# Opening loads of an eight-core low-rank-adapter kernel: smaller first blocks on two queues, row numbers on another queue, and an operand split moved ahead of the adapter columns

## The diff under test

The first slice (k = 0) of each operand is cut by columns into two blocks of 128 KB. X's two blocks go first on SyncE's queue, W's two blocks on ScalarE's. The row numbers are loaded from GpSimd's queue. ACT and DVE split the four blocks singly, and TensorE's first eight matmuls are ordered by row half and column half, each waiting for its blocks. The second group's left half of X is split before the first group's A columns, on ACT and on DVE, and the second group's A columns come after its W half.

```diff
-            sp.dma_start(ids_sb[:], ids).then_inc(ids_in, DMA)
-            for k in range(GC):
+            for c in range(2):
+                sp.dma_start(raw["X1"][:, 0, 0, c * SUB:(c + 1) * SUB], quarters[0, c]).then_inc(x_quarter_in[c], DMA)
+            for k in range(1, GC):
                 load_first(k)
@@ GpSimd
+            gp.dma_start(ids_sb[:], ids).then_inc(ids_in, DMA)
             gp.wait_ge(ids_in, DMA)
@@ ScalarE
                 for x_h in x_halves(g, h):
-                    wait_operand(product, "X", q, x_h)
-                    x_high(g, 2 * x_h, 2)
-                if h == 0 and product in H_PRODUCTS:
+                    if (g, x_h) != (1, 0):
+                        wait_operand(product, "X", q, x_h)
+                        x_high(g, 2 * x_h, 2)
+                if h == 0 and g != 1 and product in H_PRODUCTS:
                     a_high(g)
                 for w_h in w_halves(g, h):
                     wait_operand(product, "Y", q, w_h)
                     w_high(g, 2 * w_h, 2)
+                if h == 0 and g == 1:
+                    a_high(g)
@@
-            act.wait_ge(warm_cleared, 1)
+            for c in range(2):
+                act.dma_start(raw["Y1"][:, 0, 0, c * SUB:(c + 1) * SUB], quarters[1, c]).then_inc(w_quarter_in[c], DMA)
+            act.wait_ge(probe_cleared, 1)
             nc.scalar.activation(act_probe[:], h_stack[0:1, 0, 0:2].bitcast(f32), COPY)
-            for k in range(GC):
+            for c in range(2):
+                n = slice(c * SUB, (c + 1) * SUB)
+                act.wait_ge(x_quarter_in[c], DMA)
+                nc.scalar.activation(x_hi[:, 0, 0, n], raw["X1"][:, 0, 0, n],
+                                     COPY).then_inc((x_quarter_hi, x_hi_done)[c], 1)
+                act.wait_ge(w_quarter_in[c], DMA)
+                nc.scalar.activation(w_hi[:, 0, 0, c, AC:AC + SUB], raw["Y1"][:, 0, 0, n],
+                                     COPY).then_inc((w_quarter_hi, w_hi_done)[c], 1)
+            for k in range(1, GC):
                 act.wait_ge(first_in["X1", k], DMA)
                 x_high(0, k, 1)
                 act.wait_ge(first_in["Y1", k], DMA)
                 w_high(0, k, 1)
+            act.wait_ge(half_in["X1", 0], DMA)
+            x_high(1, 0, 2)
             a_high(0)
@@ VectorE (the splits of the blocks go likewise)
-            for k in range(GC):
+            for k in range(1, GC):
                 dve.wait_ge(x_hi_done, k + 1)
                 x_low(0, k, 1)
                 dve.wait_ge(w_hi_done, k + 1)
                 w_low(0, k, 1)
+            split_x(1, 0)
             a_low(0)
@@
-                    if u == (1 if s == group_of("P2", 1) else 0) and PRODUCTS[(s + 1) // GROUPS_OF] in H_PRODUCTS:
+                    a_unit = 1 if s in (0, group_of("P2", 1)) else 0
+                    if u == a_unit and PRODUCTS[(s + 1) // GROUPS_OF] in H_PRODUCTS:
                         a_low(s + 1)
@@ TensorE, first_group
-                for k in range(GC):
+                for x_part in range(2):
+                    pe.wait_ge((x_quarter_hi, x_hi_done)[x_part], 1)
+                    for c in range(2):
+                        pe.wait_ge((w_quarter_hi, w_hi_done)[c], 1)
+                        for r in range(2 * x_part, 2 * x_part + 2):
+                            plain(r, 0, c, "hh")
+                for part, low in (("lh", x_lo_done), ("hl", w_lo_done)):
+                    pe.wait_ge(low, 1)
+                    for c in range(2):
+                        for r in range(RT):
+                            plain(r, 0, c, part)
+                for k in range(1, GC):
```

More of the change, by code:

```diff
@@ L153, in product_of, with lora_kernel @@
     return PRODUCTS[n // RT // GROUPS_OF]
-def lora_kernel(nc, xT, wT, first_slices, second_halves, a_rows, b_rows, ids, row_mask, out):
+def lora_kernel(nc, xT, wT, quarters, first_slices, second_halves, a_rows, b_rows, ids, row_mask, out):
     f32, f32r, i32 = mybir.dt.float32, mybir.dt.float32r, mybir.dt.int32
@@ L193, in lora_kernel @@
         acc = ctx.enter_context(nc.psum_tensor("acc", [P, 8, BANK], f32))
-        first_in = {(name, k): sem(f"first_in_{name}_{k}") for name in ("X1", "Y1") for k in range(GC)}
+        first_in = {(name, k): sem(f"first_in_{name}_{k}") for name in ("X1", "Y1") for k in range(1, GC)}
         half_in = {(name, h): sem(f"half_in_{name}_{h}") for name in ("X1", "Y1") for h in range(2)}
@@ L202, in lora_kernel @@
         rows_ready = sem("rows_ready")
-        warm_cleared = sem("warm_cleared")
+        probe_cleared = sem("probe_cleared")
+        x_quarter_in = [sem(f"x_quarter_in{c}") for c in range(2)]
+        w_quarter_in = [sem(f"w_quarter_in{c}") for c in range(2)]
+        x_quarter_hi = sem("x_quarter_hi")
+        w_quarter_hi = sem("w_quarter_hi")
         cols_cleared = sem("cols_cleared")
@@ L275, in load_first @@
                 for n, name in enumerate(("X1", "Y1")):
-                    sp.dma_start(raw[name][:, 0, k], first_slices[k, n]).then_inc(first_in[name, k], DMA)
+                    sp.dma_start(raw[name][:, 0, k], first_slices[k - 1, n]).then_inc(first_in[name, k], DMA)
             def store_last(c):
@@ L599, in finish_last @@
                                             ALU.add).then_inc(staged, 1)
-            nc.vector.memset(h_stack[:, 0:2].bitcast(f32), 0.0).then_inc(warm_cleared, 1)
+            nc.vector.memset(h_stack[0:1, 0, 0:2].bitcast(f32), 0.0).then_inc(probe_cleared, 1)
             nc.vector.memset(h_cols[:].bitcast(f32), 0.0).then_inc(cols_cleared, 1)
@@ L608, in _ @@
                 nc.vector.memset(h_cols[:, s, ones].bitcast(f32), 1.0).then_inc(cols_cleared, 1)
-            for k in range(GC):
+            for c in range(2):
+                n = slice(c * SUB, (c + 1) * SUB)
+                dve.wait_ge((x_quarter_hi, x_hi_done)[c], 1)
+                did = nc.vector.tensor_tensor(x_lo[:, 0, 0, n], raw["X1"][:, 0, 0, n], x_hi[:, 0, 0, n], ALU.subtract)
+                if c == 1:
+                    did.then_inc(x_lo_done, 1)
+                dve.wait_ge((w_quarter_hi, w_hi_done)[c], 1)
+                did = nc.vector.tensor_tensor(w_lo[:, 0, 0, n], raw["Y1"][:, 0, 0, n], w_hi[:, 0, 0, c, AC:AC + SUB],
+                                              ALU.subtract)
+                if c == 1:
+                    did.then_inc(w_lo_done, 1)
+            for k in range(1, GC):
                 dve.wait_ge(x_hi_done, k + 1)
@@ L638, in _ @@
                         for h in x_halves(s + 1, split_part(s, u)):
-                            split_x(s + 1, h)
+                            if (s + 1, h) != (1, 0):
+                                split_x(s + 1, h)
                     if ended(n, "P2", "P4") == 0:
@@ L865, in build_program @@
     out = nc.dram_tensor("out", (ROWS, COLS), mybir.dt.float32, kind="ExternalOutput").ap()
-    xT, wT, first_slices, second_halves, a_rows, ids, row_mask = ins
-    lora_kernel(nc, xT, wT, first_slices, second_halves, a_rows, b_rows, ids, row_mask, out)
+    xT, wT, quarters, first_slices, second_halves, a_rows, ids, row_mask = ins
+    lora_kernel(nc, xT, wT, quarters, first_slices, second_halves, a_rows, b_rows, ids, row_mask, out)
     return nc
@@ L913 @@
             "wT": wT,
-            "first_slices": laid(np.stack([xT[0, 0, 0], wT[0, 0, 0]]).transpose(2, 0, 1, 3)),
+            "quarters": laid(np.stack([xT[0, 0, 0, :, 0], wT[0, 0, 0, :, 0]])
+                             .reshape(2, P, 2, SUB).transpose(0, 2, 1, 3)),
+            "first_slices": laid(np.stack([xT[0, 0, 0, :, 1:], wT[0, 0, 0, :, 1:]]).transpose(2, 0, 1, 3)),
             "second_halves": laid(np.stack([xT[0, 0, 1], wT[0, 0, 1]]).reshape(2, P, 2, 2, HALF).transpose(2, 0, 1, 3, 4)),
```

## The program it belongs to

```python
# x: (32, 128, 2048) f32, 32 adapters of rank 16
result = jnp.einsum('bsd,od->bso', x, base_weight) + base_bias
A  = lora_A_w[adapter_ids]
Bw = lora_B_w[adapter_ids]
h  = jnp.einsum('bsd,brd->bsr', x, A)
x  = x + result + jnp.einsum('bsr,bor->bso', h, Bw)
```

## Where the time went without the edit

| what | value |
|---|---|
| time, median of 3 runs | 181.8 us (181.41 to 183.75) |
| the profiled execution's own time | 181.92 us |
| its span (slowest core, core 1) | 180.4 us |
| granted TensorE clock, cores | 0.998 to 1.0 |
| PE busy | 169.4 us, 94% of the span |
| DVE busy / ACT busy | 134.0 / 76.6 us |
| the only wait of PE in the table of waits | 8.2 us, once: L760 for ACT's w_hi, L395 |
| SyncE's issue of the row numbers / of X's first slice | at 1.07 / 1.50 us |
| DMA share in the stretch 8.20 to 60 us | 0.98 to 1.05 |

### Profiler output for the unedited kernel

One profiled execution on the slowest core, in us unless ns is written; L12 is line 12 of the kernel. 1 busy time (PEld: TensorE's weight loads), 2 busy tenths in 40 slices (PEclk: granted clock), 3 DMA queues, 4 the chain that ended last, 5 costly groups with the idle time before them and its releaser, 6 DMA issues.

```text
span 180.4 us, 3265 instructions; the slowest of 8 cores (178.7 to 180.4 us)
## 1 busy us (share of the span) xinstructions
PE 169.4 (94%) x1137; PEld 157.6 (87%) x1137; DVE 134.0 (74%) x190; ACT 76.6 (42%) x110; POOL 20.2 (11%) x25
## 2 busy tenths in 40 slices
PE   0199999999999999999999999999999999999994
PEld 0199999999999999999999998888888888889883
DVE  1354945365969999999999894899999699993131
ACT  3444752357324691593805315728070350730000
POOL 1830274000040000002400000000140000000000
PEclk9999999999999999999999999999999999999999
DMA  4989999999999548900402997000040011431113
GB/s 67 267 288 341 341 329 301 299 332 335 349 356 330 219 145 203 385 25 0 116 4 76 265 300 294 0 0 0 2 120 0 0 58 58 182 113 57 58 60 116
DMA packets 8095, 30.63 MB, mean 170 GB/s; under 512 B 1296, under 2 KB 1552, under 8 KB 5776
## 3 DMA queue, kind: packets, MB, share of 16 engines
q1 hardware_dynamic: 7056, 27.29, 46.6%
q0 software_dynamic: 1024, 3.15, 6.0%
HBM read 26.23 MB, written 4.19 MB: 169 GB/s over the span
## 4 chain that ended last, share of the span: by engine, by line
PE 88%; DVE 3%; DMA 3%; issue 2%; ACT 1%; SPq 0%; DVEq 0%; ACTq 0%
PE acc L673 14%; PE acc L685 14%; PE acc L677 13%; PE acc L705 11%; PE acc L707 11%; PE acc L706 11%; PE acc L760 7%; DMA raw_Y<-first_slices 3%; PE acc L700 1%; PE acc L697 1%; PE acc L698 1%; PE acc L723 1%; PE acc L726 1%; PE acc L769 1%; DVE raw_X L523 1%
## 5 line engine op out<-in xcount | busy, mean ns | idle before, releaser
L673 PE MATMUL acc<-w_hi,x_hi 128*128 128x288 f32 (+1 forms) x228 | 66.3, 291 | 0.0
L685 PE MATMUL acc<-w_hi,x_lo 128*128 128x272 f32 (+1 forms) x228 | 64.8, 284 | 0.0
L677 PE MATMUL acc<-w_lo,x_hi 128*128 128x256 f32 x228 | 63.9, 280 | 0.0
L391 ACT ACTIVATE x_hi<-raw_X 128x1024 fp32r<-128x1024 f32 (+1 forms) x30 | 29.9, 1000 | 45.3 <-PE acc L707 25.0
L486 DVE TENSOR_TENSOR x_lo<-raw_X,x_hi 128x1024 fp32r<-128x1024 f32 (+1 forms) x30 | 34.3, 1151 | 15.5 <-ACT x_hi L391 15.4
L673 PEld LDWEIGHTS acc<-w_hi,x_hi 128*128 128x128 f32 x228 | 43.0, 189 | 0.0
L677 PEld LDWEIGHTS acc<-w_lo,x_hi 128*128 128x128 f32 x228 | 42.9, 188 | 0.0
L685 PEld LDWEIGHTS acc<-w_hi,x_lo 128*128 128x128 f32 x228 | 42.9, 188 | 0.0
L491 DVE TENSOR_TENSOR w_lo<-raw_Y,w_hi 128x1024 fp32r<-128x1024 f32 (+1 forms) x30 | 34.4, 1151 | 9.2 <-ACT w_hi L395 9.2
L705 PE MATMUL acc<-w_hi,x_hi 128*128 128x512 f32 x88 | 34.7, 394 | 0.0
L707 PE MATMUL acc<-w_hi,x_lo 128*128 128x512 f32 x88 | 34.5, 392 | 0.0
(11 more groups left out here) (56 smaller groups left out, 124.4 us busy)
## 6 DMA issues: line engine op xcount, KB each, us to landing
raw_X<-xT SPq DMA_DIRECT2D x10, 1024.0 KB, 22.3
raw_Y<-wT SPq DMA_DIRECT2D x8, 1024.0 KB, 17.6
out<-stage SPq DMA_DIRECT2D x15, 256.0 KB, 2.3
raw_X<-first_slices SPq DMA_DIRECT2D x4, 256.0 KB, 6.6
raw_Y<-first_slices SPq DMA_DIRECT2D x4, 256.0 KB, 6.9
raw_X<-second_halves SPq DMA_DIRECT2D x2, 512.0 KB, 11.3
raw_Y<-second_halves SPq DMA_DIRECT2D x2, 512.0 KB, 12.2
out<-stage SPq DMA_DIRECT2D x2, 128.0 KB, 1.7
```

Of the source, the lines that this page charges most:

```text
L391: nc.scalar.activation(x_hi[:, g % 2, k:k + n], what, COPY).then_inc(x_hi_done, 1)
L673: nc.tensor.matmul(acc[:, 2 * r + c, n], x_hi[:, g % 2, k, r * P:(r + 1) * P], w_hi[:, g % 2, k, c, n], start=first, stop=False, skip_grou ...
L677: nc.tensor.matmul(acc[:, 2 * r + c, AC:AC + SUB], x_hi[:, g % 2, k, r * P:(r + 1) * P], w_lo[:, g % 2, k, c * SUB:(c + 1) * SUB], start=F ...
L685: return nc.tensor.matmul(acc[:, 2 * r + c, n], x_lo[:, g % 2, k, r * P:(r + 1) * P], w_hi[:, g % 2, k, c, n], start=False, stop=last, ski ...
```

## Timing with the edit

The edit cost 5.3% of the run time.

The changed kernel takes 192.08 us (median, 191.03 to 192.74) against 182.11 us for the kernel before (181.41 to 183.75): ratio 1.053, 95% interval 1.049 to 1.057. The change costs about 10 us; 180.5 us was forecast. Times are medians of all runs of a kernel, and where single runs came out over 1.5% above the fastest of the same kernel, with the clock fallen on more cores, they are given apart.

What follows compares the result with a forecast made beforehand. TensorE was taken to bound the kernel, running almost without a gap after its 8.2 us starting wait, so an earlier start counts. The sum was 181.8 less 1.3, giving 180.5 us, range 179.2 to 182.2.

Steps and rivals of the forecast that it cites:

- row numbers landing perhaps 1 us later: Ahead of the A columns: this and the split of X use up 1 to 2 of 2.8 us to spare; still just fits.
- the slow case: End of the first group: A columns done 5 us later, near 22.5 us; TensorE waits 2.2 us, giving 184.0 us.
- the early start: TensorE's first matmuls: start near 5.9 us instead of 8.22, first eight end near 8.8 instead of 9.9, about 1.1 us gained.
- a slow pace that might end sooner: First matmuls, 8 in 2.05 us and later 1.11: this pace may end a little sooner; no separate size given.
- The 9.9 us: End of TensorE's first eight matmuls in the kernel before, against which the expected 8.8 us was set.
- a gain beyond 1.8 us: Ahead of the fifth group, where DVE idles 1.30 us: gain above about 1.8 us (1.3 and 0.4) turns into a wait.

## Review

### Why the prediction was wrong

**The main cause.** The change moved an 18 KB load of row numbers from the front of SyncE's queue to GpSimd's, where it stands beside 128 KB and 256 KB loads of two other queues. GpSimd then has the numbers at 6.5 to 10.1 us instead of 2.9 to 3.6, the A columns are split at 19.8 to 24.1 us instead of 16.7 to 18.7, TensorE waits 2.6 to 7.3 us at the end of the first group, and its granted clock falls from 1.00 to 0.50 (2.4 to 1.2 GHz) for 10.2 to 13.7 us. That one line, put alone into the kernel before, took 189.29 us against 182.55, +6.7 us of the whole change's +10. Taken back alone from the changed kernel, it left 186.77 us (183.17 to 188.19), by the median 5.3 us less than with it.

**Step that failed: "row numbers landing perhaps 1 us later".** Core by core GpSimd used them 3.0 to 6.5 us later. The lateness goes straight through to the A columns: from the use of the numbers to the split of the A columns it is 13.7 to 15.1 us in the kernel before and 13.3 to 16.2 in the changed one. From its issue to its landing the load took 1.7 to 2.4 us at the front of SyncE's queue, 2.0 to 2.2 us on GpSimd's with SyncE's and ScalarE's loads held until it had landed, and 4.8 to 8.4 us on GpSimd's beside them. The Trainium skill ("DMA: Bandwidth & Descriptors", Queues, rings and completion order) says that each DMA engine takes turns between queues, packet by packet. The trace agrees for most of this load: it is 16 packets of 1152 bytes and 16 of 4 bytes, and by 4.7 us 11 to 15 of the 16 large ones had started on each core. But the load has landed only with its last packet. The slowest of the large ones took 1.3 to 2.3 us (at most 0.4 us with nothing else in flight), and the last small one started at 5.9 to 7.3 us, on core 6 at 9.60. What slows single packets was not isolated.

**Step that failed: the price of the slow case.** The prediction did name this way to lose, the A columns late by 5 us, and priced it at 184.0 us: the wait alone. The clock was put at nothing, and it is about half of the loss on the two slowest cores and more on the others. Core 7 of the changed kernel leaves its wait only 2.0 us later than before (20.81 against 18.78 us) and ends 6.9 us later, so about 4.9 us came behind the wait; on all eight cores it was 4.9 to 6.8 us. In the kernel before with only the row numbers moved, core 6 shows 1.9 us at the wait and 5.8 behind it. With 56 matmuls of 192 columns added in the wait the clock held, and on the five cores where it held throughout, the loss behind the wait was 0 to 0.5 us. At 184.0 us even the slow case would have been 1.2% above the kernel before, which fits the chance of 0.04 for a loss over 2%.

**What makes the clock fall.** Idleness was the first reading, and it was too simple. With 40 matmuls of 64 columns added in the wait TensorE was never idle over 0.8 us there, and the clock fell on every core (191.25 us). With 56 of 192 columns it held through the wait on every core (188.92 us, the added matmuls' own overrun included). In the 4 us behind the wait six of every nine matmuls have only 32 or 16 columns. This suggests that the kernel before was already near the edge: its clock read 0.997 to 1.0, and in two of its 14 runs beside the experiments one core read 0.989 or 0.991. With the row numbers put back and the rest of the change kept, the clock fell on two to five cores from run to run, on one of them without any wait ahead of those matmuls. The Trainium skill ("TensorE: Matmul & The Clock Gate", The HAM clock gate) says that the low rate is the default and that activity releases it; the runs with small and with wide matmuls agree.

**Step that failed: what the early start comes from.** The prediction put a gain of 1.1 us on smaller blocks on two queues (and took off 1.3 in its sum, the rest for a slow pace that might end sooner). TensorE did start sooner in the changed kernel: the second slice began at 9.5 to 12.0 us instead of 11.7 to 13.3, more than 1.1 us sooner on six of the eight cores. But the blocks alone, with the row numbers first on SyncE's queue and the old order of the splits, gave 184.54 us and a second slice at 11.9 to 12.7 us: no gain. The kernel before with only the row numbers off SyncE's queue began its second slice at 10.2 to 11.3 us. So the sooner start came from taking the row numbers out of the way of the operands, the same move that delayed the A columns. It brought TensorE to them sooner and lengthened the wait. The Trainium skill ("DMA: Bandwidth & Descriptors", Issuing engines are not separate DMA queues) says that issuing from several engines saves only issue time; the blocks alone agree.

**Step that failed: reading one core.** The sum took 8.22 us for the first matmul from the slowest core's trace; the other seven started at 7.0 to 7.5 us. The start to be gained was smaller than that core said. The 9.9 us at which the first eight matmuls were to end was misread as well: by that trace they start at 8.22 us and take 2.05, which is 10.27.

**The split of X ahead of the A columns.** In the changed kernel it cost nothing: ScalarE stood idle for 3.7 to 8.6 us before the split of the A columns, waiting for them, on every core. With the row numbers back on SyncE's queue it can matter. Putting the old order back as well took the waits for the A columns from up to 1.3 us to none and the time from 186.77 us (183.17 to 188.19) to 184.54 (183.33 to 185.90), beside 182.55 and 182.95 for the kernel before. That points to the order as part of the rest; as the two spreads overlap, it is not shown. The prediction also said that a gain beyond 1.8 us would end in a wait of DVE ahead of the fifth group; no gain arose, so this was not put to a test. Open is where the 1.6 us of the blocks alone over the kernel before come from. In three of its four runs the clock fell to about 0.99 on one to three cores, but in one of these the core with the longest span (182.8 us) read 1.00, so the clock is not all of it.

### What to carry to other kernels

Before an index load is moved to another queue, follow it to the end of its chain (numbers, gather, split, first matmul) and compare the slack there with its landing under full load, not alone. A wait of TensorE next to a stretch of narrow matmuls is to be priced with the clock behind it: here every wait of 2.2 us or more at that place came with a fall of the clock, and 2 us of delay cost 7. Read the start on all cores, since the slowest core's row may be the odd one.

### What the runs showed of the hardware

- An 18 KB load from GpSimd's queue, from issue to landing: 2.0 to 2.2 us with no other load in flight, 4.8 to 8.4 us beside the operand loads of the changed kernel, where a few late packets of 32 decide.
- The same load first on SyncE's queue holds up the operands behind it: first matmul at 7.0 to 8.2 us with it, 5.4 to 6.3 us without it.
- PE busy 1.00 and a granted clock falling to 0.50 stand in the same rows, where the matmuls had 64 columns; with matmuls of 192 columns in the same place it stayed at 1.00.
- A clock of 0.50 for 10.2 to 13.7 us from the wait on went with 4.9 to 6.8 us of added time behind the wait; where it held throughout, 0 to 0.5 us were added.
